# A new order of the attention stages, with unread matmuls ahead of three of them

**Profiler page.** One profiled execution on the slowest core, in us unless ns is written; L12 is line 12 of the kernel. 1 busy time (PEld: TensorE's weight loads), 2 busy tenths in 40 slices (PEclk: granted clock), 3 DMA queues, 4 the chain that ended last, 5 costly groups with the idle time before them and its releaser, 6 DMA issues. The chain is left out here.

```text
span 805.4 us, 22294 instructions
## 1 busy us (share of the span) xinstructions
PE 602.0 (75%) x7096; PEld 483.1 (60%) x7097; DVE 469.5 (58%) x1207; ACT 341.8 (42%) x734; POOL 439.4 (55%) x576
## 2 busy tenths in 40 slices
PE   6335787777787877786774300999999999999991
PEld 4223565555665555564553200889989889988771
DVE  1136777667776676775662312368666667665752
ACT  1014445444344444434433100656555556555550
POOL 4024466666666676736655330056666666666663
PEclk9667877878877787876876655899999999999996
DMA  6233332333332243331321019112323322223211
GB/s 204 73 86 88 97 99 71 110 112 109 109 110 83 80 113 109 109 106 44 105 70 36 26 48 314 28 37 47 53 39 52 52 48 42 37 41 48 41 22 20
DMA packets 77133, 62.84 MB, mean 78 GB/s; under 512 B 38949, under 2 KB 72182, under 8 KB 76694
## 3 DMA queue, kind: packets, MB, share of 16 engines
q1 hardware_dynamic: 59862, 44.00, 19.6%
q0 software_dynamic: 14224, 11.95, 9.3%
q10 hardware_dynamic: 2992, 6.17, 2.3%
HBM read 36.28 MB, written 17.54 MB: 67 GB/s over the span
## 5 line engine op out<-in xcount | busy, mean ns | idle before, releaser
L1078 PE MATMUL HP<-xh,W1H 128*128 128x256 f16 (+1 forms) x464 | 119.9, 260 | 1.6 <-issue 0.8
L1079 PE MATMUL HP<-xl,W1H 128*128 128x256 f16 (+1 forms) x464 | 118.8, 258 | 0.0
L1080 PE MATMUL HP<-xh,W1L 128*128 128x256 f16 (+1 forms) x464 | 118.8, 258 | 0.0
L392 POOL DMA_INDIRECT slots<-XR,slotu x64 | 79.3, 1239 | 67.3 <-DVE slotu L660 46.7
L1093 PE MATMUL OP<-W2H,hh 128*128 x392 | 106.8, 273 | 0.2
L1095 PE MATMUL OP<-W2H,hl 128*128 x392 | 106.8, 273 | 0.0
L1094 PE MATMUL OP<-W2L,hh 128*128 x392 | 106.8, 273 | 0.0
L1137 ACT ACTIVATE hf<-HP,b1s 128x256 f32<-128x256 f32 (+1 forms) x232 | 88.3, 431 | 22.9 <-PE HP L1080 22.9
L1318 POOL TENSOR_TENSOR xb<-X,b2s 128x512 f32<-128x512 f32 (+1 forms) x29 | 30.1, 1040 | 122.4 <-DVE r L1248 97.8
L1240 DVE TENSOR_TENSOR hl<-hf,hh 128x512 f16<-128x512 f32 (+1 forms) x116 | 74.2, 648 | 28.4 <-ACT hh L1147 28.2
L1330 POOL DMA_INDIRECT out<-y,du x49 | 81.3, 1659 | 13.9 <-issue 11.6
(11 more groups left out here) (196 smaller groups left out, 1564.3 us busy)
## 6 DMA issues: line engine op xcount, KB each, us to landing
stg<-in_w SPq DMA_DIRECT2D x32, 512.0 KB, 4.9
X<-slots SPq DMA_DIRECT2D x20, 258.0 KB, 2.7
QA<-qkh SPq DMA_DIRECT2D x64, 41.2 KB
KA<-qkh SPq DMA_DIRECT2D x64, 41.2 KB
out<-HR SPq DMA_DIRECT2D x16, 128.0 KB
W2L<-in_patch_t SPq DMA_DIRECT2D x6, 288.0 KB, 8.4
H<-in_txt SPq DMA_DIRECT2D x16, 91.0 KB
HR<-in_txt SPq DMA_DIRECT2D x16, 91.0 KB
```

The source lines that it names most:

```text
L392: nc.gpsimd.indirect_dma_start(out=a["slots"], out_offset=bass.IndirectOffsetOnAxis(ap=slotu[0:n, half, c:c + 1], axis=0), in_=XR[0:n, hal ...
L1078: mm(out, wh, xh[:, par, k, 0:n], start=(k == 0), stop=False)
L1079: mm(out, wh, xl[:, par, k, 0:n], start=False, stop=False)
L1080: ins = mm(out, wl, xh[:, par, k, 0:n], start=False, stop=(k == KD - 1))
```

**Timings so far.**

- median of 3 runs: 811.07 us (810.54 to 813.04)
- profiled execution: 807.35 us
- its span: 805.4 us
- TensorE busy: 602.0 us (75%)
- VectorE busy: 469.5 us (58%)
- GpSimd busy: 439.4 us (55%)
- ScalarE busy: 341.8 us (42%)

**Reference program.**

```python
h = concat([tok(x), txt], axis=1)                 # 16 x 165 x 256
h = h + attn(layernorm(h))                        # rope, causal, 16 heads of 16
# moe(layernorm(h)):
logits = x_flat @ router_w
gate_vals, gate_idx = top_k(logits, 2)
gate_w = softmax(gate_vals)
out = gelu(x_flat @ w1 + b1) @ w2 + b2            # of the chosen experts
expert_out = norm(x_flat + out) * gamma + beta
h = h + sum over the two experts of gate_w * expert_out
```

**Modification.** All five engines get a new order of stages within a pass. The first transpose of a sequence (`x_turn`, with `x_high` and `x_low`) moves to the end of the pass before; `x2_turn` goes between sums and values, and `logits` behind the values. Ranks, places and scatters move one pass later (`b - 4`), so there are five pipeline depths, and one more pass at the end. The ranks move from PSUM bank A7 to A6. `keep_busy` issues 12, 12 and 20 matmuls of 128 columns into an unread corner of AQ ahead of the third round of scores, the fourth, and the sums. The residual rows `HR` are loaded in the pass that uses them, and their result is stored a pass later.

```diff
+            def keep_busy(n, b):
+                await_(pe, "rt_ok", 2 * (b if there(b) else NB - 1) + 2)
+                for _ in range(n):
+                    mm(AQ[:, 1, 512 - P:512], ident_b[:, :], ident_b[:, :], start=True, stop=True, skip_group_check=True)
...
             pe.wait_ge(s["rows_in"], 32)
+            x_turn(0)
             def one(b, par):
                 if there(b):
-                    x_turn(b)
+                    project_qk(b, par)
+                if there(b - 4):
+                    ranks(b - 4)
+                if there(b - 3):
+                    project(b - 3)
                 if there(b - 1):
                     scores(b - 1, 1 - par, 0)
                 if there(b - 2):
                     scores_turned(b - 2, par, 0)
-                if there(b):
-                    project_qk(b, par)
-                if there(b - 3):
-                    project(b - 3)
                 if there(b - 1):
+                    project_v(b - 1, 1 - par, b + 1 if there(b) else b)
                     scores(b - 1, 1 - par, 1)
-                    project_v(b - 1, 1 - par, b + 1 if there(b) else b)
                 if there(b - 2):
                     scores_turned(b - 2, par, 1)
                 if there(b - 1):
+                    keep_busy(12, b)
                     scores(b - 1, 1 - par, 2)
...
                 if there(b - 1):
+                    keep_busy(12, b)
                     scores(b - 1, 1 - par, 3)
                 if there(b - 2):
                     scores_turned(b - 2, par, 3)
+                if there(b + 1) and there(b):
+                    x_turn(b + 1)
+                if there(b - 1):
+                    maxima_turn(b - 1)
+                if there(b - 2):
+                    keep_busy(20, b)
+                    sums(b - 2)
                 if there(b - 3):
                     x2_turn(b - 3)
-                if there(b - 1):
-                    maxima_turn(b - 1)
+                if there(b - 2):
+                    values(b - 2, par)
                 if there(b - 3):
                     logits(b - 3)
-                if there(b - 2):
-                    sums(b - 2)
-                    values(b - 2, par)
-                if there(b - 3):
-                    ranks(b - 3)
```

More of the change, by code:

```diff
@@ L187, in stage_attention @@
         AT = [ps("AT0", [P, 512]), ps("AT1", [P, 512])]
+        LG, RK = (bank[:, 0:2 * E].rearrange("p (a e) -> p a e", a=2) for bank in (A7, A6))
         acc = [A7[:, 0:D], AQ[:, 0, 0:D], AQ[:, 1, 0:D], AS[0][:, 0:D], AS[1][:, 0:D]]
@@ L194, in stage_attention @@
                  "oh_ok ol_ok pj_ps h2_ok h2_out gate_step ve2_ok rsp2 rs2_ok x2_ok x2b_ok x2t_ps x2t_ok "
-                 "lg_ps df_ok ed_ok cnt_ok rk_ps slot_ok row_ok scattered norm_step route_step").split()
+                 "lg_ps df_ok ed_ok cnt_ok rk_ps slot_ok row_ok scattered norm_step route_step place_step").split()
         s = {n: sem(n) for n in names}
@@ L210, in rounds @@
         def rounds(eng, one):
-            for b in range(3):
+            for b in range(5):
                 one(b, b % 2)
[L214 to L217, removed]
+            with eng.Fori(0, (NB - 6) // 2) as g:
+                one(g * 2 + 5, 1)
+                one(g * 2 + 6, 0)
+            for b in range(NB - 1, NB + 4):
                 one(b, b % 2)
@@ L283, in _ @@
                 sp.dma_start(KA[6:71:64, par, :, 0:S], a["ones_row"]).then_inc(s["rows_in"], 16)
-            load_w1(0)
             def one(b, par):
-                if there(b) and there(b - 1):
-                    await_(sp, "w1lo", b)
-                    load_w1(b)
                 if there(b + 1):
@@ L292, in one @@
                     load_rows(H, b + 1, s["h_in"])
-                if there(b - 1):
-                    await_(sp, "w2lo", b - 1)
-                    load_w2(b - 1)
-                if there(b - 3):
-                    store_h2(b - 3)
+                if there(b):
+                    await_(sp, "w1lo", b)
+                    load_w1(b)
+                    await_(sp, "w2lo", b)
+                    load_w2(b)
+                if there(b - 4):
+                    store_h2(b - 4)
+                if there(b - 3):
+                    normed, stored = b - 3, 32 * (b - 3)
+                    if not isinstance(b, int):
+                        normed, stored = sp.to_reg(normed), sp.to_reg(stored)
+                    await_(sp, "x2_ok", normed)
+                    await_(sp, "h2_out", stored)
+                    load_rows(HR, b - 3, s["hr_in"])
                 if there(b):
@@ L333, in _ @@
             pool.wait_ge(s["const_in"], 16 * (len(CONSTS) + 1))
-            nc.gpsimd.tensor_copy(XR[:, :, :, D + 1:D + 2].rearrange("p a c o -> p a (c o)"), route_c[:, 18:22].rearrange("p (a b) -> p a b", a=2)).then_inc(s["ready"], 1)
+            first = route_c[:, 18:22].rearrange("p (a b) -> p a b", a=2)
+            nc.gpsimd.tensor_copy(XR[:, :, :, D + 1:D + 2].rearrange("p a c o -> p a (c o)"), first).then_inc(s["ready"], 1)
             pool.wait_ge(s["cleared"], 1)
@@ L398, in one @@
             def one(b, par):
-                if there(b - 2):
-                    select(b - 2, range(2))
                 if there(b):
                     rope(b)
-                if there(b - 2):
-                    select(b - 2, range(2, 4))
-                if there(b - 3):
-                    rsqrt(mv2, rs2, nm2, nb2, "2", b - 3)
+                if there(b + 1) and there(b):
+                    rsqrt(mv1, rs1, nm1, nb1, "1", b + 1)
+                if there(b - 4):
+                    scatter(b - 4)
                 if there(b):
@@ L409, in one @@
                 if there(b - 2):
+                    select(b - 2, range(4))
                     select(b - 2, range(4, 6))
-                if there(b + 1) and there(b):
-                    rsqrt(mv1, rs1, nm1, nb1, "1", b + 1)
+                if there(b - 3):
+                    rsqrt(mv2, rs2, nm2, nb2, "2", b - 3)
                 if there(b - 2):
@@ L416, in one @@
                     gates(b - 3)
-                    scatter(b - 3)
             rounds(pool, one)
@@ L504, in one @@
             def one(b, par):
-                if there(b):
-                    x_high(b, par)
                 if there(b - 3):
@@ L510, in one @@
                     exps(b - 2, 0)
+                if there(b):
+                    highs(b)
                 if there(b - 1):
                     v_copy(b - 1, 1 - par)
+                if there(b + 1) and there(b):
+                    xn_apply(b + 1)
                 if there(b - 2):
                     exps(b - 2, 1)
+                    exps(b - 2, 2)
+                    exps(b - 2, 3)
                 if there(b):
-                    highs(b)
-                if there(b - 2):
-                    exps(b - 2, 2)
+                    w_high(b, 0)
+                if there(b + 1) and there(b):
+                    x_high(b + 1, 1 - par)
                 if there(b - 3):
                     x2_apply(b - 3)
-                if there(b - 2):
-                    exps(b - 2, 3)
+                if there(b):
+                    w_high(b, 1)
                 if there(b - 3):
@@ L525, in one @@
                     x2_copy(b - 3)
[L526 to L529, removed]
-                if there(b - 3):
                     gate_exp(b - 3)
-                if there(b):
-                    w_high(b, 0)
             xn_apply(0)
+            x_high(0, 0)
             rounds(act, one)
@@ L607, in w_low @@
                                                op0=ALU.mult, op1=ALU.subtract).then_inc(s[done], 1)
-            RS = 7
+            RS = 5
             both = [bank[:, 0:KD * S].rearrange("p (k t) -> p k t", k=KD) for bank in AT]
@@ L638, in choose @@
                 for half in range(2):
-                    ins = nc.vector.max(m8[:, half, :], A7[:, half * E:(half + 1) * E])
+                    ins = nc.vector.max(m8[:, half, :], LG[:, half, :])
                 link(ins, alone=True)
                 for half in range(2):
-                    ins = nc.vector.max_index(i8[:, half, :], m8[:, half, :], A7[:, half * E:(half + 1) * E])
+                    ins = nc.vector.max_index(i8[:, half, :], m8[:, half, :], LG[:, half, :])
                 link(ins)
@@ L654, in place @@
                 dve.wait_ge(s["rk_ps"], b + 1)
-                ranked = A7[:, 32:32 + 2 * E].rearrange("p (a c e) -> p a c e", a=2, c=1).to_broadcast([P, 2, 2, E])
+                ranked = RK[:, :, :].rearrange("p a (c e) -> p a c e", c=1).to_broadcast([P, 2, 2, E])
                 nc.vector.tensor_tensor(prod[:, :, :, :], onehot[:, :, :, :], ranked, ALU.mult)
@@ L659, in place @@
                 link(nc.vector.tensor_tensor(run[:, :], run[:, :], cnt[:, 1, :], ALU.add))
+                await_(dve, "scattered", 64 * b)
                 nc.vector.tensor_copy(slotu[:, :, :], slotf[:, :, :]).then_inc(s["slot_ok"], 1)
             norm1_stats(0)
+            x_low(0, 0)
```

(33 more changed lines are left out.)

**Predicted.** The prediction took a ring of waits, then VectorE, to bound the attention loop: 16 passes at 2.5 us less give 40 us, the extra drain pass gives back about 2, so 772 us, range 748 to 800.

**After the run.** New time over old: 1.0494, so slower.

| | before | after |
|---|---|---|
| median | 811.71 us (810.54 to 813.04, 4 runs) | 852.15 us (849.79 to 853.34, 4 runs) |
| profiled execution, span | 807.35, 805.4 us | 853.34, 851.6 us |
| a pass of the attention loop, mean of eleven | 24.17 us | 27.88 us |
| last scatter of the attention part begins at | 470.1 us | 515.1 us |

The ratio is 1.0494, 95% interval 1.0462 to 1.0526: slower by 40.4 us, where 772 us had been forecast. A pass is measured in the timeline, between ScalarE's conversions of the fifth and of the sixteenth sequence's rotated q and k (123.72 to 389.60 us before, 122.29 to 428.99 us after). Eleven passes of 3.71 us more are 40.8 us; from the sixteenth conversion to the last scatter it is 80.5 us before and 86.1 us after.

The account below looks back on a forecast made before the run.

Parts of the forecast that it names:

- Two waits removed give back about 3 us of a pass.: Attention loop: TensorE's waits for low half (16.3 us) and second norm (17.6), ten passes, go; about 3 us a pass.
- 9.1 us for the exponentials: TensorE's wait in ten passes, said to stay because each round of scores still waits for ScalarE and VectorE.
- the ring of waits: Attention loop: with no engine saturated, a pass is waits between engines, plus TensorE work at the lower clock level.
- the 16.3 us wait: TensorE's idle time in ten passes for the low half of the turned rows, expected to go nearly whole.
- Holding the clock gives back 2 to 3 us, the unread matmuls cost about 2.: TensorE a pass: full clock for values, sums, transposes could return 2 to 3 us; 44 unread matmuls cost about 2.
- Then VectorE limits, 22.5 us a pass.: Attention loop: VectorE's 18.2 us busy plus some 4 us waiting for scores; 22.5 us a pass, 2.5 less.
- The base: The attention loop's 16 passes before the change, each taken as about 25 us long.
- The extra drain pass gives back about 2 us.: Extra pass of ranks, places and scatters at the loop's end, gives back about 2 of the 40 us gained.
- The way to the other side (825 us): Clock stays low, unread matmuls take 4 us on TensorE's path, residual reload delays VectorE; about 825 us; slower 0.13.

Follow-up runs that it names:

- one later variant, at 870.71 us: The 828.06 us kernel with the maxima's transfer put ahead of the spread of q and k in SyncE's list: 870.71 us, ratio 1.0726.
- the kernel of 828.06 us: Changed kernel with scatter moved late, residual between maxima rounds, weights' halves behind the second norm, rows loaded two sequences ahead behind the spread: 828.06 us.

**Why the prediction was wrong.**

The main cause: in the new order GpSimd takes the first norm's root, a pass's four scatter transfers (5.7 us with their gaps) and the low halves between the rope and the causal selections (its masking of the exponentials) that sums and values need. In the kernel before, the scatter ran ahead of the rope, while TensorE projected q and k. From the rope to the end of the sixth selection it is now 15.7 us, where it was 6.1 to 7.1. TensorE waits 51 us in nine passes for these selections, which it did not do before, and the pass takes 27.9 us in place of 24.2. Eleven such passes cost 40.8 us, and the whole kernel lost 40.4. Two runs show it. With 3.7 us of idle work added to GpSimd ahead of the selections the pass grew by 2.98 us (895.95 us), although GpSimd idles 6.8 us of each pass for the gates. With scatter, gates and the copy of the routed rows moved behind the selections, and buffers so that none of them waits for a landing, the kernel took 823.02 us in place of 852.15: 29 of the 40 us came back. The scatter alone back at its old place ahead of the rope was not run.

Point by point:

- **"Two waits removed give back about 3 us of a pass."** The waits did go, and a third of 9.1 us for the exponentials, which was to stay, went too. But idle time ahead of a matmul is not the price of what it waits for: the ring of waits turned up at the next link. The early transpose alone on the kernel before removed the 16.3 us wait too, and took 839.76 us, and 845.80 us with the next rows loaded earlier, 26 and 33 us more than the kernel before beside it; in both traces another wait, for SyncE's transfers directly or through VectorE, stood in its place. So these runs do not price the idle time by itself.
- **"Holding the clock gives back 2 to 3 us, the unread matmuls cost about 2."** The kind was right, the sizes were not. Between 150 and 400 us the granted clock went from 0.77 to 0.88, and TensorE's other work from 191.5 to 152.1 us (178.8 less 26.7), that is from 18.5 to 17.0 us a pass. Against the changed kernel without these matmuls (clock 0.75, 18.9 us a pass) the gain is 1.9 us. The price was 3.0 us a pass. Gain and price are both off the path in the changed kernel: without these matmuls it took 855.81 us, no difference beyond the intervals. In the kernel before they cost 2.2% (832.40 us), and with the scatter moved 3 us (819.29 against 816.15). Only one later variant, at 870.71 us, came out ahead of its twin without them (873.98 us), with intervals that overlap slightly.
- **"Then VectorE limits, 22.5 us a pass."** This is the step that failed: the path was GpSimd's list and not VectorE's, and the pass took 27.9 us. The sum took VectorE's busy time and the waits of its maxima, and never walked GpSimd's list, though the change gives it in full: all selections behind scatter and low halves. A pass of 22.5 us had no row behind it for the links of that list. VectorE's own sum came out at 23.3 us, 21.3 busy (18.2 in the forecast) and 2.0 of waits for scores (4 in the forecast); in the rest of the pass it waits for others, 3.6 us of it for ScalarE behind GpSimd's selections. The base was off as well: a pass before took 24.17 us and not 25, so that even 22.5 us would have been 1.7 us less a pass and not 2.5.
- **"The extra drain pass gives back about 2 us."** From the sixteenth sequence's conversion to the last scatter it was 5.6 us more. Small, and of the right sign.
- **The way to the other side (825 us)** had the sign by luck, with the wrong reasons: the clock rose, the unread matmuls took 3.0 us a pass but not on the path, and no row shows VectorE waiting for the reloaded residual rows in the changed kernel.

What stays open: how much of the 29 us is the scatter's place alone; what holds the pass near 25 us once it is moved; and whether this order can win. Every further move there met the order of SyncE's list (875 us with the next rows behind a store and its landing, 828 us with the maxima's transfer behind the spread of q and k, 871 us with the spread behind the maxima), which the traces name but no run isolates.

**What to carry to other kernels.**

When a change reorders several engines' lists, walk one pass around the ring, engine by engine, from each engine's new list; the idle time of one engine says only where the ring shows, not what it is made of, and an engine that idles a quarter of the pass can be on it. Work whose buffer stays taken until a transfer lands (a scatter, a store) needs a buffer more before it can be moved late. Matmuls that only hold the clock have a price of their own (3.0 us a pass here), and the level they hold can be gone before the work that was to have it: here a wait of 3.73 us stood between, and most of the value matmuls ran at a granted clock of 0.50.

**What the runs showed of the hardware.**

VectorE's split of W1 took nearly four times as long beside GpSimd's low halves and selections. Groups by line, 150 to 400 us, before and after:

```profile
L605 DVE SCALAR_TENSOR_TENSOR W1L<-stg,W1H 128x1024 f32 x10 | 12.3, 1225 | 0.0
```

```profile
L602 DVE SCALAR_TENSOR_TENSOR W1L<-stg,W1H 128x1024 f32 x9 | 40.6, 4511 | 0.0
```

GpSimd's smaller selections went from 408 to 888 ns at the same time. The Trainium skill, "SBUF — State Buffer", section "Who interferes with whom", says that a VectorE instruction with two inputs in SBUF contends with a GpSimd instruction that reads SBUF, and calls the port pair that they share an exclusive lock. The trace agrees in kind: the split stretches over several of GpSimd's instructions, 270.38 to 274.91 us, and loses 3.3 us, more than the longest of them took (1.44 us). In the kernel with four powers added ahead of them (895.95 us) the split ran beside the powers and took 1.23 us again. It was not the limit: that kernel's pass was the longer one.

A scatter's landing is far behind its issue: in the kernel with the scatter behind the selections (913.96 us) the last issue ended at 259.09 us and the second norm, which waits for the landing, began at 262.71 us (3.6 us); in the one with the norm's own tile (863.23 us) it was 256.28 us and, for the copy into the routed rows, 262.20 us (5.9 us). And SyncE's twelve transfers that spread q and k took it 7.5 us to issue in the kernel of 828.06 us (2.52, 2.53, 1.24 and 1.24 us for four, four, two and two of them), nearly a third of a pass, so what stands behind them in its list is late by that much.
